# Linear attention of a two-layer transformer: queries with channels on partitions, keys multiplied with values before they are normed, and a new order of the last stage on each engine

### Which function is being tuned?

```python
def _L1_attn_ref(X, W_in, b_in, W_out, b_out):
    QKV = jnp.einsum('bsd,ed->bse', X, W_in) + b_in
    Q, K, V = jnp.split(QKV, 3, axis=-1)
    Q = rope(Q, D // 2)              # rotates pairs of the first 128 channels by position
    K = rope(K, D // 2)
    A = jnp.sum(feature_map(K) * V, axis=-2)     # K / norm of the row, summed over tokens
    Y = A[:, None, :] * Q
    return jnp.einsum('bsd,ed->bse', Y, W_out) + b_out + X

x = x + _L0_attn_ref(_layernorm(x), ...)          # softmax attention, 16 heads
x = x + _L0_ffn_ref(_layernorm(x), ...)           # 8 experts, top 2, and a shared one
x = x + _L1_attn_ref(_layernorm(x), W_in, b_in, W_out, b_out)
x = x + _L1_ffn_ref(_layernorm(x), w1, w2, w3)    # ternary weights: sigmoid(x1) * x2, then w3
```

### What was edited?

Queries now come out of TensorE with channels on the partitions (weights stationary, tokens moving), so that the bias is added per partition in ScalarE's eviction, GpSimd rotates them on 64 partitions with a transposed table, and Y needs no transpose: ScalarE multiplies by the column of A and rounds, VectorE makes the rest. The channels' order puts the two halves of a rotated pair on equal partitions. VectorE multiplies keys by values without the inverse norm, and TensorE applies it in the token sum, with the products stationary and the inverse norm as 64 equal moving columns. Each engine has a new order in phase B. Some semaphores are merged, and the new table is one more load.

```diff
 PATTERN_B = {
-    "tensor": "GGFKYFKFYKFKKNNKGF",
-    "scalar": "GGFKYFKFYKFKKNNKGF",
-    "vector": "GFYFGFYKKKKNKNGKFF",
-    "gpsimd": "GGYYKKKKKKGNNFFFFF",
+    "tensor": "GGFKKYFFYKFKKNNKGF",
+    "scalar": "GGFKKYFFYKFKKNNKGF",
+    "vector": "GFYKKKKKFGFYNNGKFF",
+    "gpsimd": "GKKKGYYKKKGNNFFFFF",
 }
...
+        def pairs(buf):
+            return buf[:, :].rearrange("p (c n) -> p c n", c=KD)
...
             def keys(b):
-                for _ in range(3):
-                    yield
-
+                yield
+                yield
                 pool.wait_ge(b_ssm, b + 1)
                 ops.tensor_tensor(krn[:, :], ssm[:, :], mhalf[:, :], ALU.pow).then_inc(b_krn, 1)
+                yield
                 pool.wait_ge(b_qev, b + 1)
-                rot = v2(qb, NT)[:, :, 0:P].rearrange("p t (e j) -> p t e j", e=2)
-                t1, t2 = (u[:, :].rearrange("p (t e j) -> p t e j", t=NT, e=2) for u in (qt1, qt2))
-                cb = c1r[:, 0].rearrange("p t (o j) -> p t o j", o=1).broadcast_to([P, NT, 2, 64])
-                rotate(rot, t1, t2, rot, cb, c1r[:, 1], b_qrot, b + 1).then_inc(b_qr, 1)
+                half = P // 2
+                q, t1, t2 = (pairs(u)[0:half] for u in (qb, qt1, qt2))
+                cos, sin = (cs1t[0:half, i * S:(i + 1) * S] for i in range(2))
+                ops.tensor_tensor(t1, q, cos.rearrange("p (o n) -> p o n", o=1).broadcast_to([half, KD, S]), ALU.mult)
+                ops.tensor_tensor(t2[:, 0], q[:, 1], sin, ALU.mult)
+                ops.tensor_tensor(t2[:, 1], q[:, 0], sin, ALU.mult).then_inc(b_qrot, 1)
+                pool.wait_ge(b_qrot, b + 1)
+                ops.tensor_tensor(q[:, 0], t1[:, 0], t2[:, 0], ALU.subtract)
+                ops.tensor_tensor(q[:, 1], t1[:, 1], t2[:, 1], ALU.add).then_inc(b_qr, 1)
...
                 act.wait_ge(b_q, b + 1)
-                ops.activation(qb[:, :], bS[1], ACT.Copy).then_inc(b_qev, 1)
-                for _ in range(4):
-                    yield
+                if b >= 1:
+                    act.wait_ge(b_ylo, b)
+                else:
+                    act.wait_ge(c_in["b3"], 32)
+                for c in range(KD):
+                    ins = ops.activation(qb[:, c * S:(c + 1) * S], bS[1][:, c * S:(c + 1) * S], ACT.Identity,
+                                         bias=cs1t[:, 2 * S + c:2 * S + c + 1])
+                ins.then_inc(b_qev, 1)
+                for _ in range(3):
+                    yield
+                act.wait_ge(b_A, b + 1)
+                ops.activation(a_col[:, :], bS[1][:, 0:KD * AW].rearrange("p (c n) -> p c n", c=KD)[:, :, 0], ACT.Copy).then_inc(b_a, 1)
+                yield
 
             def mix(b):
-                transposed(yT_hi[:, :])
+                act.wait_ge(b_qr, b + 1)
+                act.wait_ge(b_a, b + 1)
+                for c in range(KD):
+                    ops.activation(yT_hi[:, c * S:(c + 1) * S], qb[:, c * S:(c + 1) * S], ACT.Copy, scale=a_col[:, c:c + 1]).then_inc(b_yhi, 1)
...
                 dve.wait_ge(b_ssq, at(b, NT, NT))
                 ops.tensor_scalar(ssm[:, :], ssq[:, :], NORM_EPS2, None, ALU.max).then_inc(b_ssm, 1)
-                k = v2(kvs, NT)[:, :, 0:P].rearrange("p t (e j) -> p t e j", e=2)
+                k = v2(kvs, NT)[:, :, 0:D].rearrange("p t (c n) -> p t c n", c=KD)[:, :, :, 0:P // 2]
                 t1, t2 = (u[:, :].rearrange("p (t e j) -> p t e j", t=NT, e=2) for u in (kt1, kt2))
                 cb = c1r[:, 0].rearrange("p t (o j) -> p t o j", o=1).broadcast_to([P, NT, 2, 64])
                 ops.tensor_tensor(t1, k, cb, ALU.mult)
@@ -1356,21 +1382,20 @@
                 ops.tensor_tensor(k[:, :, 0, :], t1[:, :, 0, :], t2[:, :, 0, :], ALU.subtract)
                 link(ops.tensor_tensor(k[:, :, 1, :], t1[:, :, 1, :], t2[:, :, 1, :], ALU.add))
                 yield
-                dve.wait_ge(b_krn, b + 1)
-                for t in range(NT):
-                    kv = v2(kvs, NT)[:, t, :]
-                    ops.scalar_tensor_tensor(out=v2(kvp, NT)[:, t, :], in0=kv[:, 0:D], scalar=krn[:, t:t + 1], in1=kv[:, D:2 * D],
-                                             op0=ALU.mult, op1=ALU.mult).then_inc(b_kvp, 1)
-                yield
-                dve.wait_ge(b_A, b + 1)
-                dve.wait_ge(b_qr, b + 1)
-                ops.tensor_tensor(v2(yb, NT), v2(qb, NT), bS[1][:, 0:D].rearrange("p (o n) -> p o n", o=1).broadcast_to([P, NT, D]),
-                                  ALU.mult).then_inc(b_y, 1)
+                kv = v2(kvs, NT)
+                ops.scalar_tensor_tensor(out=v2(kvp, NT), in0=kv[:, :, 0:D], scalar=1.0, in1=kv[:, :, D:2 * D],
+                                         op0=ALU.mult, op1=ALU.mult).then_inc(b_kvp, 1)
+                yield
                 yield
 
             def mix(b):
                 x = xB[b]
-                transposed(yT_hi[:, :], yT_lo[:, :])
+                for c in range(KD):
+                    h = slice(c * S, (c + 1) * S)
+                    dve.wait_ge(b_yhi, at(b, KD, c + 1))
+                    ins = ops.scalar_tensor_tensor(out=yT_lo[:, h], in0=qb[:, h], scalar=a_col[:, c:c + 1], in1=yT_hi[:, h].bitcast(F32),
+                                                   op0=ALU.mult, op1=ALU.subtract)
+                ins.then_inc(b_ylo, 1)
...
+            def over_tokens(buf, k):
+                return buf[:, :].rearrange("p (t k n) -> p k t n", t=NT, k=KD)[:, k]
...
                     if t == 0:
                         pe.wait_ge(t_lo, turn["G", b])
                         if b >= 1:
-                            pe.wait_ge(b_y, b)
+                            pe.wait_ge(b_a, b)
                     exact_b((bS[1], bC[1])[t], cT_hi, cT_lo, t, O_WIN, 3 * D, D, 3 * D, 0).then_inc(b_kv, 1)
                     yield
                 pe.wait_ge(b_ssq, at(b, NT, 1))
-                for t in range(NT):
-                    ins = exact_b(bS[1][:, t * D:(t + 1) * D], cT_hi, cT_lo, t, O_WIN, 3 * D, 0, D, 0)
+                for c in range(KD):
+                    ps = bS[1][:, c * S:(c + 1) * S]
+                    for k in range(KD):
+                        wh, wl = (wB(w, O_WIN, k, 3 * D, c * P, (c + 1) * P) for w in (wb_hi, wb_lo))
+                        xh, xl = (over_tokens(v, k) for v in (cT_hi, cT_lo))
+                        nc.tensor.matmul(ps, wh, xh, start=k == 0, stop=False)
+                        nc.tensor.matmul(ps, wh, xl, start=False, stop=False)
+                        ins = nc.tensor.matmul(ps, wl, xh, start=False, stop=k == KD - 1)
                 ins.then_inc(b_q, 1)
                 yield
                 yield
                 yield
-                pe.wait_ge(b_kvp, at(b, NT, NT))
+                pe.wait_ge(b_kvp, b + 1)
+                pe.wait_ge(b_krn, b + 1)
+                pe.wait_ge(b_qev, b + 1)
                 pe.wait_ge(b_ssq, at(b, NT, NT))
-                pe.wait_ge(b_qev, b + 1)
-                for t in range(NT):
-                    ins = nc.tensor.matmul(bS[1][:, 0:D], ones[:, :], v2(kvp, NT)[:, t, :], start=t == 0, stop=t == NT - 1)
+                for c in range(KD):
+                    for t in range(NT):
+                        ins = nc.tensor.matmul(bS[1][:, c * AW:(c + 1) * AW], v2(kvp, NT)[:, t, c * P:(c + 1) * P], krn[:, t:t + 1].broadcast_to([P, AW]),
+                                               start=t == 0, stop=t == NT - 1)
                 ins.then_inc(b_A, 1)
                 yield
 
             def mix(b):
-                pe.wait_ge(b_y, b + 1)
-                transposed(("Y", b), yb)
-                yield
-                pe.wait_ge(t_lo, turn["Y", b])
+                yield
+                pe.wait_ge(b_ylo, b + 1)
                 small(b_x, b + 1)
                 for t in range(NT):
-                    ins = exact_b(bC[0][:, t * D:(t + 1) * D], yT_hi, yT_lo, t, O_WOUT, D, 0, D, 3 * D)
+                    ps = bC[0][:, t * D:(t + 1) * D]
+                    nc.tensor.matmul(ps, sel_r[:, :], br_r[:, 3 * D:4 * D], start=True, stop=False)
+                    ins = exact(ps, lambda k: yT_hi[:, k * S + t * P:k * S + (t + 1) * P], lambda k: yT_lo[:, k * S + t * P:k * S + (t + 1) * P],
+                                lambda k: wB(wb_hi, O_WOUT, k, D, 0, D), lambda k: wB(wb_lo, O_WOUT, k, D, 0, D), KD, first=False)
                 ins.then_inc(b_at, 1)
...
 def channel_order():
-    return np.concatenate([np.arange(0, D // 2, 2), np.arange(1, D // 2, 2), np.arange(D // 2, D)])
+    h = D // 2
+    return np.concatenate([np.arange(0, h, 2), np.arange(h, h + P // 2), np.arange(1, h, 2), np.arange(h + P // 2, D)])
```

More of the change, by code:

```diff
@@ L113, in at, with build @@
     return n * per + k
-def build(nc, x, w_a, w_e, w_b, tern12, tern3, rbias, brows, rope0, rope1, eye, tri, etab, out):
+def build(nc, x, w_a, w_e, w_b, tern12, tern3, rbias, brows, rope0, rope1, rope1t, eye, tri, etab, out):
     ctx = ExitStack()
@@ L167, in build @@
         ssq, ssm, krn = sb("ssq", NT), sb("ssm", NT), sb("krn", NT)
```

(43 more changed lines are left out.)

### What does the profiler show before the change?

The page is one execution under the profiler, slowest core; times in us unless marked ns, Lnnn a source line. Parts: engine busy times, 40 slices in busy tenths (PEclk is TensorE's granted clock), DMA queues, the critical chain, the costliest instruction groups (busy, mean ns, idle before and its releaser), DMA issues.

```text
span 658.5 us, 10435 instructions
## 1 busy us (share of the span) xinstructions
PE 518.3 (79%) x3538; PEld 417.7 (63%) x3538; DVE 414.7 (63%) x1048; ACT 275.5 (42%) x587; POOL 297.5 (45%) x394
## 2 busy tenths in 40 slices
PE   3658789877888888888797869995267989988976
PEld 2434456555565665647486769885157888877875
DVE  4643647656576676756567647894456777777652
ACT  2426363633727365551633436753022334323322
POOL 4355523615546261630433546793666544533200
PEclk9667879997999999997999889998588999999987
DMA  8700010110201010010064345333411011100000
GB/s 296 308 2 16 3 33 0 50 18 1 65 1 34 17 34 18 17 33 2 4 233 117 113 82 159 104 97 123 142 48 33 13 36 49 49 17 11 8 17 32
DMA packets 32020, 40.10 MB, mean 61 GB/s; under 512 B 9856, under 2 KB 28032, under 8 KB 31072
## 3 DMA queue, kind: packets, MB, share of 16 engines
q1 hardware_dynamic: 26304, 25.83, 12.0%
q0 software_dynamic: 4432, 9.33, 5.5%
q10 hardware_dynamic: 1232, 4.26, 1.9%
HBM read 27.25 MB, written 12.03 MB: 60 GB/s over the span
## 4 chain that ended last, share of the span: by engine, by line
PE 43%; DVE 25%; ACT 12%; issue 6%; POOL 6%; DMA 4%; another core or an unknown queue 1%; SPq 0%; ACTq 0%; DVEq 0%; POOLq 0%
PE bank_p L1410 4%; PE bank_c L1511 3%; ACT pT L870 3%; DVE nmx L1100 3%; PE bank_s L1540 3%; PE bank_c L1492 3%; PE bank_p L1414 3%; PE bank_g L1414 3%; PE bank_s L1410 2%; PE bank_p L1416 2%; PE bank_p L1415 2%; ACT fT_hi L790 2%; DVE fhd L1393 2%; PE bank_g L1416 2%; PE bank_g L1415 2%
## 5 line engine op out<-in xcount | busy, mean ns | idle before, releaser
L870 ACT ACTIVATE pT<-bank_s 128x512 f32<-128x512 f32 x128 | 69.5, 596 | 38.7 <-PE bank_s L1540 37.9
L1100 DVE TENSOR_REDUCE nmx<-bank_c 128x2 f32<-128x512 f32 x70 | 48.0, 685 | 31.9 <-PE bank_c L1511 25.4
L570 POOL TENSOR_TENSOR rt<-raw,rope_sb 128x384 f32<-128x384 f32 x14 | 14.0, 1000 | 91.7 <-ACT raw L802 85.9
L680 POOL DMA_INDIRECT xt<-h_rows,tb_x x39 | 38.7, 992 | 35.3 <-DMA tb_x<-row_ids 15.1
L1511 PE MATMUL bank_c<-kT,qT 64*128 64x256 f32 x140 | 35.7, 336 | 20.0 <-DVE nmx L1100 19.3
L1511 PEld LDWEIGHTS bank_c<-kT,qT 64*128 64x128 f32 x140 | 21.5, 191 | 39.7 <-DVE nmx L1100 32.5
L1540 PE MATMUL bank_s<-qT,kT 64*128 64x512 f32 x128 | 36.6, 515 | 9.8 <-ACT pT L870 6.5
L1100 DVE TENSOR_REDUCE nmx<-bank_s 128x2 f32<-128x512 f32 x53 | 34.3, 682 | 13.8 <-PE bank_s L1511 9.1
L733 POOL DMA_INDIRECT yg<-y_rows,row x32 | 31.6, 987 | 18.4 <-DMA y_rows<-yt 9.8
L1021 DVE TENSOR_TENSOR mh_lo<-bank_s,mh_hi 128x512 fp32r<-128x512 f32 (+1 forms) x42 | 27.2, 647 | 18.4 <-ACT mh_hi L790 18.3
L1492 PE MATMUL bank_c<-pT,vv 128*32 128x256 f32 x512 | 35.5, 396 | 1.4 <-ACT pT L870 1.2
(11 more groups left out here) (300 smaller groups left out, 1794.9 us busy)
## 6 DMA issues: line engine op xcount, KB each, us to landing
y_rows<-yt SPq DMA_DIRECT2D x39, 128.0 KB, 2.0
we_raw<-in_w_e SPq DMA_DIRECT2D x4, 1216.0 KB, 14.5
xL<-in_x SPq DMA_DIRECT2D x8, 256.0 KB, 3.1
xW<-in_x SPq DMA_DIRECT2D x8, 256.0 KB, 2.8
h_rows<-hB SPq DMA_DIRECT2D x8, 256.0 KB
x_mid<-xW SPq DMA_DIRECT2D x8, 256.0 KB, 2.4
xB<-x_mid SPq DMA_DIRECT2D x8, 256.0 KB, 4.6
out_y<-xB SPq DMA_DIRECT2D x8, 256.0 KB, 2.1
```

Of the source, the lines that this page charges most:

```text
L680: ops.indirect_dma_start(xt[i % 4][:, :], None, h_d[:, :], bass.IndirectOffsetOnAxis(ap=tb_x[:, i:i + 1], axis=0)).then_inc(m_in[i % 4], 16)
L870: ops.activation(probs(a, h, tc), bS[h], ACT.Exp).then_inc(a_exp, 1)
L1100: ops.tensor_reduce(dst, first_bank(b, u).rearrange("p (st n) -> p st n", st=NT), AX.X, ALU.max, negate=True).then_inc(a_max, 1)
```

### How long did it take before?

| | |
|---|---|
| median of 3 runs | 657.09 us (655.61 to 659.2) |
| profiled execution, its own time | 660.32 us |
| its span | 658.5 us |
| TensorE (PE) busy | 518.3 us, 79% |
| VectorE (DVE) busy | 414.7 us, 63% |
| ScalarE (ACT) busy | 275.5 us, 42% |
| GpSimd (POOL) busy | 297.5 us, 45% |

### What was predicted before the run?

With no engine full, VectorE's fixed order was taken to bound the last stage. 2.8 us more less 2.0 made 0.8 per step, 4 us for five full steps, less 1 to 2 at the edges: 659.5 us, between 650 and 667.

### Did it help?

The edit cost 3.5% of the run time.

The changed kernel takes 679.99 us (median of 4 runs, 677.02 to 686.27), the kernel before 656.35 in the same comparison (4 runs, 651.7 to 659.2): a ratio of 1.0348, 95% interval 1.0285 to 1.0411. It is slower. The profiled executions have spans of 676.3 and 658.5 us.

What follows compares the result with a forecast made beforehand.

Steps and rivals of the forecast that it cites:

- slower the likeliest of three: Whole kernel: chances 0.30 faster, 0.31 within half a per cent, 0.39 slower.
- The stretch between the first and second fhd grows by 2.8 us: Last stage, VectorE's chain: 3.3 us become 6.1 with second eviction, yT parts, key rotation and kvp; 2.8 more per step.
- The end of the step, from dhT_lo to the residual add of the feed-forward part, gets 2.0 us shorter: Full step's end: without yb, Y's transposes and half the token sum, 0.95 us where the trace has 3.0.
- From hD to dhT_lo the waits stay and only stand empty: Full step: waits for GpSimd's power and for dhT_hi stay, now empty; no change in time was counted.
- GpSimd's query rotation on 64 partitions meets VectorE elsewhere: Last stage: an unknown; the rotation takes GpSimd longer and meets VectorE at other places; no size given.
- The steps at the edges win 1 to 2 us back: Steps without a combine, at the stage's edges: the shorter query path wins back 1 to 2 us.

### Why was the prediction wrong?

The measured outcome, 3.5% slower, comes from the new order of the last stage. The changed operations run in the old orders took as long as the kernel before (ratio 1.0003, 0.9963 to 1.0043); with the new orders the ratio is 1.0348. In a full step, 20.35 us before and 23.58 after, two stretches grow. Between the first and the second fhd (sigmoid(x1) * x2 of a chunk) the new order puts a second eviction of keys and values with its squares, the key rotation and kvp (keys times values), and that stretch goes from 3.30 to 6.32 us. And because VectorE gets late there, TensorE waits 3.92 us ahead of the down product, runs the first part of it at half clock, and the stretch from hD (the normed input of the feed-forward part) to dhT_lo (the rest of its transpose) goes from 2.12 to 3.62 us.

The prediction was 659.5 us, 650 to 667, with slower the likeliest of three. It had the first of these two stretches right and nothing for the second. Step by step:

- **The stretch between the first and second fhd grows by 2.8 us, since work that lay in shadows comes onto the chain.** Right: it grew by 3.02. With the key rotation left out of the changed kernel the stretch fell by 1.4 us. The rotation had not been quite free, though: left out of the kernel before, the whole step fell by 0.35.
- **The end of the step, from dhT_lo to the residual add of the feed-forward part, gets 2.0 us shorter.** This term was mis-sized: it is 0.83. Without the product yb (Y = A * Q) ahead of the add, 0.59 us are won (chT_lo to the add, from 1.20 to 0.61). The way to chT_lo, the rest of hC's transpose (hC is the normed input of attention), got only 0.24 shorter, from 2.37 to 2.13. The prediction put the four transposes of Y into that way, but the transposes in it are those of hC, and they stayed; those of Y stood later, at 568.24 us in the kernel before. From the end of dhT_lo to the add the prediction had 0.95 us and it took 2.04, since the transposes of hC (0.64), their rounding (0.61) and what follows it start only when dhT_lo is done. They go to the same bank as the transposes of hD, and TensorE, done with the token sum (1.00 us now, 1.13 before), waits 0.66 us for dhT_lo to have been read out.
- **From hD to dhT_lo the waits stay and only stand empty.** This is the step that failed: 2.12 us became 3.62. I looked at VectorE's chain alone and not at what TensorE does while VectorE is late. It now stands still for 3.92 us ahead of the down product, its granted clock is then 0.50 (546.0 to 548.5 us), that is 1.2 GHz, for some 3.5 us, and the down product ends after hD. With the wait filled by idle products and the query rotation gone the 2.12 us were back and a step took 22.09 us; with the query rotation alone gone it took 23.60. The Trainium skill, "TensorE: Matmul & The Clock Gate", section "Part 1: The HAM clock gate", states the same two levels, 1.2 and 2.4 GHz, set by how busy the array has lately been; the trace agrees, with 0.50 behind the long wait and 1.00 where it was filled.
- **GpSimd's query rotation on 64 partitions meets VectorE elsewhere.** Named as an unknown and left out of the sum. It does: two hD take 2.10 us beside it, 0.73 without. It would have cost 1.35 us per step by itself (hD to dhT_lo is 3.47 us in a step that kept its clock, in the changed kernel with the key rotation left out), but lay in the shadow of the half clock. The Trainium skill, "SBUF — State Buffer", section "Who interferes with whom", says that tensor_scalar can enter a 2-port mode of VectorE, and that in such a mode it and GpSimd contend for a shared port pair, which one of them holds for a whole instruction. hD is a tensor_scalar from SBUF to SBUF; the trace agrees as to the contention (2.10 and 0.73 us), while no run here shows the mode.
- **The steps at the edges win 1 to 2 us back.** Wrong: the fill of the pipeline, up to the fourth hC, lost 4.8 us. The first step with keys loses 4.4 us of that (first to second hC, 8.34 before and 12.78 after), as hC of the next sequence stands behind all the key work in VectorE's new order, and VectorE waits 4.50 us there for ScalarE's squares; with the old orders that distance is 8.35 us. The rest behind the eighth hC lost 0.4.

By size: 0.8 us per step were forecast and 3.23 came, 2.4 more. Of these 1.2 are the end of the step, 1.5 the way from hD to dhT_lo and 0.2 the stretch between the fhd, less 0.46 in the two small stretches. In the traces the four full steps make 12.8 us, the fill 4.8 and the rest 0.4. That is the 17.8 us between the spans, once the 0.2 us by which the changed kernel reached the stage sooner are taken off. The medians lie 23.6 us apart, as the traced execution of the kernel before was 4.0 us above its median and that of the changed one 1.8 below.

### What carries over to other kernels?

When each engine has a fixed order, price a moved operation by the wait that it leaves as well as by the one that it enters: 1.4 us of key rotation cost 0.35 where VectorE had to wait for GpSimd anyway and 1.4 between two links of the chain. Then look at the engines that wait for the one that got later: a longer wait on TensorE can be paid twice, once as the wait and again as products at half clock, here 1.5 us per step. And when two delays end at the same operation, taking one away can show nothing: without the query rotation a step stayed at 23.60 us, and with TensorE's wait filled too it fell to 22.09. Take both away in one run.

### What did the runs show of the hardware?

In the changed kernel a wait of 3.92 us on TensorE was followed by a granted clock near half in each of four full steps (0.50 over 546.0 to 548.5 us, over 570.0 to 572.5 and over 594.0 to 596.0, 0.54 over 617.0 to 619.5). With the key rotation left out the wait was 2.53 us, and the clock fell behind two of four such waits. With only VectorE's and GpSimd's orders put back, waits of 1.94 to 1.97 us were followed by a fall in two steps and by none in two. Behind the waits of 1.62 us with all the old orders, and of 0.95 in the kernel before, it stayed at 1.00. Filling the wait with 32 products of 256 columns kept the clock at 1.00 from 520 to 620 us and did not delay the down product.

VectorE and GpSimd slow each other, both ways: two hD operations took 2.10 us beside the query rotation and 0.73 alone, one kvp of 512 elements 1.76 beside it and 0.69 without, and GpSimd's power of two elements per partition 0.84 beside VectorE's key rotation and 0.70 alone. On GpSimd, rotating the same queries on 64 partitions took longer than on 128, each beside some work of VectorE: its first product 1.28 us (64x512) where it had been 0.80 (128x256), all five operations 4.24 us where they had been 2.94.
